# Placing rotated k and q heads from SBUF to SBUF, with a scratch only for the last sixteen q heads

**Profiler page.** How to read it: one execution, slowest core, us unless ns; L and a number is a source line. 1 busy time by engine, 2 the same in 40 slices (tenths; PEclk the granted TensorE clock), 3 DMA queues, 4 the chain that set the end, 5 groups by cost and what they waited for, 6 DMA issues and landing times. The chain is left out here.

```text
span 176.4 us, 3343 instructions; the slowest of 8 cores (175.3 to 176.4 us)
## 1 busy us (share of the span) xinstructions
PE 126.8 (72%) x1183; PEld 74.7 (42%) x1186; DVE 123.3 (70%) x301; ACT 118.4 (67%) x264; POOL 45.7 (26%) x141
## 2 busy tenths in 40 slices
PE   0000000397659899888899998989999899979891
PEld 0000000397648466744465554434343344424461
DVE  1999999999274475709996499472708867996721
ACT  3999998644351896789155698684964845988330
POOL 1000000000005000001156143262310358987830
PEclk9999999999996988888888888888888888888887
DMA  5899993000006998795034343048910000000002
GB/s 95 240 323 305 249 237 98 0 4 4 4 0 154 278 308 295 184 213 108 1 123 124 119 126 120 0 128 272 234 30 0 0 0 0 2 0 4 25 34 89
DMA packets 7743, 19.97 MB, mean 113 GB/s; under 512 B 880, under 2 KB 3888, under 8 KB 7248
## 3 DMA queue, kind: packets, MB, share of 16 engines
q1 hardware_dynamic: 6576, 15.58, 33.0%
q10 hardware_dynamic: 1152, 4.19, 8.0%
HBM read 18.25 MB, written 1.47 MB: 112 GB/s over the span
## 5 line engine op out<-in xcount | busy, mean ns | idle before, releaser
L535 PE MATMUL psK<-ssm_apart,ssm_v 128*32 128x32 f32 x384 | 11.9, 274 | 35.5 <-ACT ssm_apart L289 35.5
L1041 DVE TENSOR_REDUCE mx<-psP 128x2 f32<-128x512 f32 (+2 forms) x40 | 22.9, 604 | 12.3 <-PE psP L863 7.1
L535 PEld LDWEIGHTS psK<-ssm_apart,ssm_v 128*32 128x32 f32 x384 | 11.6, 192 | 35.7 <-issue 35.7
L1008 ACT ACTIVATE prob<-psS 128x512 f32<-128x512 f32 x32 | 18.7, 605 | 11.7 <-PE psS L890 11.4
L1159 ACT ACTIVATE w_signs<-w_stage 128x1024 bf16<-128x1024 f32 x16 | 16.9, 1054 | 4.6 <-PEq L767 3.2
L1118 POOL TENSOR_SCALAR_AFFINE_SELECT prob<-prob 128x256 f32<-128x256 f32 x32 | 13.0, 409 | 19.7 <-ACT prob L1008 19.1
L1165 ACT ACTIVATE w_stage<-w_stage 128x1024 f32<-128x1024 f32 x16 | 16.9, 1059 | 0.3
L760 PE MATMUL psP<-sb_wo,att 128*128 128x512 f32 (+1 forms) x32 | 14.1, 712 | 0.0
L678 POOL MEMSET ln_power<- 128x3 f32 x1 | 0.1, 101 | 50.9 <-POOLq L150 50.9
L289 ACT ACTIVATE ssm_apart<-ssm_w,consts 128x576 f32<-128x576 f32 (+2 forms) x10 | 7.7, 841 | 7.2 <-DVE ssm_w L495 7.2
L1109 POOL CAST mh<-mx 128x8 bf16<-128x8 f32 x8 | 1.5, 191 | 35.2 <-DVE mx L1041 35.2
(11 more groups left out here) (214 smaller groups left out, 325.2 us busy)
## 6 DMA issues: line engine op xcount, KB each, us to landing
w_stage<-in_w SPq DMA_DIRECT2D x8, 512.0 KB, 10.3
w_stage<-in_w ACTq DMA_DIRECT2D x8, 512.0 KB, 3.6
heads_q<-in_padding SPq DMA_DIRECT2D x1, 1920.0 KB, 21.6
sb_wq<-in_wq SPq DMA_DIRECT2D x1, 1024.0 KB, 9.3
sb_wo<-in_wo SPq DMA_DIRECT2D x1, 1024.0 KB, 14.1
b_rows<-in_b SPq DMA_DIRECT2D x1, 1024.0 KB, 7.0
rope<-in_rope SPq DMA_DIRECT2D x1, 640.0 KB, 7.3
q_rows<-rope_parts SPq DMA_DIRECT2D x4, 160.0 KB, 3.3
```

Of the source, the lines that this page charges most:

```text
L535: mm = nc.tensor.matmul(psK[bank][j * STEP:(j + 1) * STEP, row - first], V[:, part, :, h], apart[:, part, :, :, h], start=(part == 0), sto ...
L1008: nc.scalar.activation(prob[:, (g // 2) % 2, i % (2 * GQ), :], o[:, :], ACT.Exp, scale=DK ** -0.5).then_inc(s_exp, 1)
L1041: done(nc.vector.tensor_reduce(to, of, AX.X, ALU.max, negate=True), n)
```

**Timings so far.**

| what | before |
|---|---|
| time, median of 3 (lowest to highest) | 178.51 us (178.11 to 179.24) |
| the profiled execution: time, span of its slowest core | 178.11 us, 176.4 us |
| busy: PE, VectorE (DVE), ScalarE (ACT), GpSimd (POOL) | 126.8, 123.3, 118.4, 45.7 us |
| sign pass, size pass of a weight chunk (ACT, L1159, L1165) | 1.05, 1.06 us |
| stores of q parts (q_rows<-rope_parts), issue to landing | 3.3 us |
| loads of q (heads_q<-q_rows, 320 KB and 160 KB), issue to landing | 4.4, 5.0 us |
| granted TensorE clock from 62 us on | 0.81 to 0.84 |

**Task.**

```python
h = _L0_tok_ref(...)                       # state-space kernel, 192 rows of 512
h = jnp.concatenate([h, txt], axis=1)      # 320 rows
h = h + _L0_attn_ref(_layernorm(h), Wq, Wk, Wv, Wo)
h = h + _L0_ffn_ref(_layernorm(h), w1, b1, w2, b2)

# attention: 32 q heads, 8 k/v heads, 16 numbers a head
q = _rope(q)
k = _rope(k)
qg = q.reshape(B, HKV, G, S, dk)
scores = jnp.einsum('bhgqd,bhkd->bhgqk', qg, k) / jnp.sqrt(jnp.float32(dk))
attn = jax.nn.softmax(scores + mask, axis=-1)
out = jnp.einsum('bhgqk,bhkd->bhgqd', attn, v)
```

**Modification.** k and q heads 0 to 15 are written from `rope_parts` straight to their rows in SBUF, eight partitions of the target a transfer, 40 KB each. SyncE issues one copy of each part in the projection, ScalarE the second copy of the high parts; heads 8 to 15 are issued by SyncE at the start of the attention, in six transfers. Heads 16 to 31 still go through DRAM, one store a part, in a layout where a row of eight heads is contiguous; their four loads are issued behind the first rows of maxima. PE waits for k and heads 0 to 7 before group 0, for heads 8 to 15 before group 2, for the rest before group 4. The three filler products are gone, and the five weight chunks stand 3, 1, 1 before the cuts of the units instead of 2, 1, 2. The host arranges the columns of wq and wk and the rope table so that heads run fastest across the partitions.

```diff
@@ -83,7 +83,7 @@
     pair = np.arange(PAIRS, dtype=np.float32)
     theta = np.float32(1.0) / np.power(np.float32(10000.0), np.float32(2.0) * pair / np.float32(DK)).astype(np.float32)
     ang = (np.arange(SEQ, dtype=np.float32)[:, None] * theta[None, :]).astype(np.float32)
-    cos, sin = (np.tile(f(ang).astype(np.float32).T, (P // PAIRS, 1)) for f in (np.cos, np.sin))
+    cos, sin = (np.tile(np.repeat(f(ang).astype(np.float32).T, KV, axis=0), (2, 1)) for f in (np.cos, np.sin))
     rope = np.stack([cos, sin, sin, cos], axis=1)
     ident = np.eye(P, dtype=np.float32)
     i = np.arange(P)
@@ -121,7 +121,7 @@
     parts = lambda a: [modes(a[..., 0]), modes(a[..., 1])]
     shared = [log_dt, modes(L0_tok_inv_A_real), modes(L0_tok_A_imag)] + parts(arr(L0_tok_B_ri))
 
-    split = lambda w: np.ascontiguousarray(arr(w).reshape(KC, P, -1, PAIRS, 2).transpose(1, 0, 4, 2, 3).reshape(P, KC, 2, -1))
+    split = lambda w: np.ascontiguousarray(arr(w).reshape(KC, P, -1, KV, PAIRS, 2).transpose(1, 0, 5, 2, 4, 3).reshape(P, KC, 2, -1))
     blocks = lambda w, n: np.ascontiguousarray(arr(w).reshape(n, P, -1).transpose(1, 0, 2))
 
     by_groups = lambda w: arr(w).reshape(KC, 2, GQ, DK, D).transpose(0, 2, 1, 3, 4).reshape(D, D)
@@ -558,16 +558,17 @@
 
     ROWS = 3 * DK
 
-    def __init__(self, nc, sb, sem, k_rows, q_rows, padding):
+    def __init__(self, nc, sb, sem, scratch, padding):
         self.nc, self.padding = nc, padding
         self.q = sb("heads_q", [P, HEADS, SEQ], BF16)
         self.k = sb("heads_k", [P, KV, SEQ], BF16)
         self.s_fill = sem("s_heads_filled")
         self.s_in = [sem(f"s_heads_in{u}") for u in range(3)]
-        self.s_stored = [sem(f"s_parts_stored{u}") for u in range(3)]
-
-        self.rows = (KV * PAIRS, P, P)
-        self.scratch = [k_rows, q_rows[0:HEADS // 2], q_rows[HEADS // 2:HEADS]]
+
+        self.s_first, self.s_stored = sem("s_first_heads_in"), sem("s_parts_stored")
+        self.scratch = scratch
+        self.HIGH, self.LOW = ((0, DK), (0, 2 * DK), (0, 2 * DK)), ((2 * DK,), (DK,), (DK,))
+        self.PLACED = 6 * 16
 
     def fill(self, engine):
 
@@ -586,19 +587,27 @@
 
         self.parts = sb("rope_parts", [P, 3, 2, 2, SEQ], BF16)
 
-    def store_part(self, engine, u, part):
-
-        rows = self.scratch[u][:, part * DK:(part + 1) * DK, :].rearrange("h (c e) t -> h c (e t)", e=2)
-        engine.dma_start(rows, self.parts[0:self.rows[u], u, part].rearrange("p e t -> p (e t)")).then_inc(self.s_stored[u], 16)
-
-    def load(self, engine, u):
-
-        engine.wait_ge(self.s_stored[u], 32)
-        dst = self.k if u == 0 else self.q[:, (u - 1) * 16:u * 16]
-        rows = self.scratch[u].rearrange("h c t -> c h t")
-        both, high = (dst[DK:3 * DK], dst[0:DK]) if u == 0 else (dst[0:2 * DK], dst[2 * DK:3 * DK])
-        engine.dma_start(both, rows).then_inc(self.s_in[u], 16)
-        engine.dma_start(high, rows[0:DK]).then_inc(self.s_in[u], 16)
+    def place(self, engine, u, part, at, eight=0):
+
+        to, done = (self.k, self.s_in[0]) if u == 0 else (self.q, self.s_in[1] if eight else self.s_first)
+        rows = slice(eight * P // 2, (eight + 1) * P // 2)
+        for e in range(2):
+            row = at + e * PAIRS
+            engine.dma_start(to[row:row + PAIRS, eight * KV:(eight + 1) * KV, :], self.parts[rows, u, part, e, :]).then_inc(done, 16)
+
+    def store_part(self, engine, part):
+
+        rows = self.scratch[part].rearrange("e n c h t -> (n c h) e t")
+        engine.dma_start(rows, self.parts[:, 2, part]).then_inc(self.s_stored, 16)
+
+    def load(self, engine):
+
+        engine.wait_ge(self.s_stored, 32)
+        for n in range(2):
+            dst = self.q[:, (n + 2) * KV:(n + 3) * KV]
+            for at, parts in ((0, (0, 1)), (2 * DK, (0,))):
+                rows = self.scratch[parts[0]:parts[-1] + 1, :, n].rearrange("p e c h t -> (p e) c (h t)")
+                engine.dma_start(dst[at:at + DK * len(parts)].rearrange("r h t -> r (h t)"), rows).then_inc(self.s_in[2], 16)
 
 
 def project(nc, env, heads, X, signs):
@@ -635,10 +644,10 @@
             for u in range(len(UNITS)):
                 for part in range(2):
                     sp.wait_ge(s_lo if part else s_hi, 2 * u + 2)
-                    heads.store_part(sp, u, part)
-                if u == 1:
-                    heads.load(sp, 0)
-                    heads.load(sp, 1)
+                    if u < 2:
+                        heads.place(sp, u, part, (heads.LOW if part else heads.HIGH)[u][0])
+                    else:
+                        heads.store_part(sp, part)
 
 
         @block.vector
@@ -707,6 +716,10 @@
                 for eo in range(2):
                     act.wait_ge(s_rot, 2 * u + eo + 1)
                     nc.scalar.copy(parts[0:rows, u, 0, eo], rot[0:rows, u % 2, eo]).then_inc(s_hi, 1)
+                if u < 2:
+                    act.wait_ge(s_hi, 2 * u + 2)
+                    act.wait_ge(heads.s_fill, 48)
+                    heads.place(act, u, 0, heads.HIGH[u][1])
 
             nc.scalar.activation(warm[:, :], ident[:, 0:1], ACT.Exp)
             act.wait_ge(s_v, 1)
@@ -809,7 +822,6 @@
                 if g % 2:
                     tiles.append(("last", g // 2))
 
-        CLOCK = 3
         EVEN_WEIGHTED, ODD_WEIGHTED, ODD_PART, JOIN, IN_PLACE, INVERT, NORMALISE, PROJECT = 4, 0, 1, (1, 0), (1, 1), ((1, 2), (1, 3)), (1, 4), (0, 1, 2)
 
         TAIL = ["weighted", (1, 0), "in place", (1, 1), (2, 0), (3, 0)]
@@ -820,13 +832,18 @@
 
         @block.sync
         def _(sp):
-            heads.load(sp, 2)
+            for part in range(2):
+                for at in (heads.LOW if part else heads.HIGH)[1]:
+                    heads.place(sp, 1, part, at, eight=1)
             for g in range(KV):
 
                 sp.wait_ge(s_free, number[("turn", g)] + 1)
                 rows = q[R:RM, GQ * g:GQ * g + GQ]
                 sp.dma_start(rows[:, :, 0:2 * P], mT[:, g, :]).then_inc(s_mrow[g], 16)
                 sp.dma_start(rows[:, :, 2 * P:SEQ].rearrange("r (u e) t -> r u e t", e=2), mT2[:, g, :].rearrange("p (e t) -> p e t", e=2)).then_inc(s_mrow[g], 16)
+                if g == 0:
+
+                    heads.load(sp)
             b1_in, b2_in = env["bias_in"]
             sp.dma_start(env["b1"][:, :], b1_in.partition_broadcast(P)).then_inc(env["s_bias"], 16)
             sp.dma_start(env["b2"][:, :], b2_in.partition_broadcast(P)).then_inc(env["s_bias"], 16)
@@ -931,16 +948,17 @@
                 pe.wait_ge(s_odd, 2 * m + 2)
                 nc.tensor.matmul(psW[1][:, 0:SEQ], heads.swap[:, :], den[:, :], start=True, stop=True).then_inc(s_swap, 1)
 
-            for _ in range(CLOCK):
-                nc.tensor.matmul(psM[0][:, :], consts[:, 0:P], consts[:, 0:512], start=True, stop=True)
-            pe.wait_ge(heads.s_in[0], 32)
-            pe.wait_ge(heads.s_in[1], 32)
+            pe.wait_ge(heads.s_in[0], heads.PLACED)
+            pe.wait_ge(heads.s_first, heads.PLACED)
 
             for g in range(-AHEAD, KV):
                 m = g + AHEAD
+                if m == KV // 4:
+
+                    pe.wait_ge(heads.s_in[1], heads.PLACED)
                 if m == KV // 2:
 
-                    pe.wait_ge(heads.s_in[2], 32)
+                    pe.wait_ge(heads.s_in[2], 64)
                 for unit in range(UNITS):
                     if m < KV:
                         maxima(m, unit)
@@ -1134,7 +1152,7 @@
     RING = 8
     CHUNKS = 2 * D * INNER // (P * CHUNK)
 
-    DURING_PROJECTION, BEFORE_LAYERS = (2, 1, 2), 14
+    DURING_PROJECTION, BEFORE_LAYERS = (3, 1, 1), 14
 
     def __init__(self, nc, sb, sem, w1, w2):
         self.nc = nc
@@ -1652,7 +1670,7 @@
                 sp.dma_start(dst if len(w.shape) != len(dst.shape) else dst[tuple(slice(None) for _ in w.shape)], w).then_inc(env["s_attn_w"], 16)
 
         env["loads_early"], env["loads_late"] = loads_early, loads_late
-        heads = Heads(nc, sb, sem, nc.dram_tensor("k_rows", (KV, 2 * DK, SEQ), BF16).ap(), nc.dram_tensor("q_rows", (HEADS, 2 * DK, SEQ), BF16).ap(), padding)
+        heads = Heads(nc, sb, sem, nc.dram_tensor("q_rows", (2, 2, 2, PAIRS, KV, SEQ), BF16).ap(), padding)
         state_space(nc, env, ssm, X, heads)
         signs = Signs(nc, sb, sem, w1, w2)
         env["b1"], env["b2"], env["b1_halves"] = sb("b1_rows", [P, INNER]), sb("b2_rows", [P, D]), sb("b1_halves", [P, INNER // 2])
```

**Predicted.** It took PE's waits between q's rotation and the first maxima product as the bound: 3.24 us less of fillers, 0.7 back, 2.5 net, 0.3 allowed for waits; 178.5 - 2.2 = 176.3 us, range 175.0 to 178.4.

**Outcome.** Slower: a run takes 2.2% more time than it did.

| | before | changed |
|---|---|---|
| median (lowest to highest) | 178.47 us (178.11 to 179.24) | 182.38 us (182.07 to 183.44) |
| ratio, 95% interval | | 1.0216 (1.017 to 1.0262) |
| profiled execution: time, span of its slowest core | 178.11 us, 176.4 us | 182.07 us, 180.4 us |
| busy PE, DVE, ACT, POOL | 126.8, 123.3, 118.4, 45.7 us | 124.4, 123.5, 118.0, 45.5 us |

What follows compares the result with a forecast made beforehand.

Steps and rivals of the forecast that it cites:

- The bound at the start: Between q's rotation and the first maxima product: PE waits; round trip through DRAM ends at about 77 us, under the fillers.
- Start at 76.2 us instead of 78.73: First maxima products on PE: 3.24 us less of fillers, 0.7 us back for later block change, 2.5 us net gain.
- Second eight heads: Heads 8 to 15, six transfers behind the block change: issued to about 79.5 us, wanted at about 81.5, so room.
- Last sixteen heads: Loads behind the first rows of maxima: issued about 82 us, wanted about 86, after first scores; 0.3 us allowed for waits there.
- The other side: Strongest opposing case: last sixteen or second eight heads late, PE waits 2 to 3 us, start's gain given back, 179.0 us.
- Chances: For the whole kernel's time: faster by over 1% 0.61, within 1% 0.32, slower by over 1% 0.07.
- within 1%: Outcome for the whole kernel: time within 1% of the kernel before, chance 0.32.

**Why the prediction was wrong.**

The main cause of the 3.9 us: the four loads of the last sixteen q heads ran on four and two of the 16 DMA engines, since the new scratch layout gives them an outermost dimension of 4 and 2. The packets took 8.7 us (84.2 to 92.9) where PE wanted the data at 89.0, PE waited 4.5 us, and its granted clock then stood at 0.50 for 6.8 us. A load of 512 KB of weights ran between them and made it 8.7 instead of 7.1 us. With the layout of the scratch changed so that a load has 32 or 16 rows in one dimension (which splits its stores and moves two of them later), the packets took 3.1 us, no core waited, and the kernel took 177.0 us instead of 182.4.

- **The bound at the start.** The prediction saw PE held there by the block change and by the fillers that cover the round trip. Right: the first q heads were in at 76.2 to 77.8 us, 77.1 on the slowest core, under fillers that ended at 77.8 to 78.9. Removing the fillers alone still gained nothing (178.4 us beside 178.0): the slowest core's round trip ended at 78.4 us and its clock then stood at 0.50.
- **Start at 76.2 us instead of 78.73.** Right: 74.7 to 76.1 us on the eight cores, 2.2 us gained on the core that is the slowest after the change. Its first eight heads were in at 75.0 us, as forecast; ScalarE's issues took 0.73 us each instead of 0.5, but its last copy came 0.4 us later than on the same core before, where 0.6 was forecast.
- **Second eight heads: issued to about 79.5, wanted at 81.5, 0.3 us of wait.** Right: up to 79.8, and 0 to 0.6 us of wait.
- **Last sixteen heads: issued at about 82, wanted after the first scores, no wait beyond the 0.3 us.** This is the step that failed. The issues began at 82.7 us and took 2.6 us; with a landing of the kind before, 4 to 5 us from issue, the last load, issued at 84.7, would have been in at about 89 to 90, just about when PE wanted it (89.0). It landed at 93.0, 8 us behind its own issue. The prediction took the new loads, with longer contiguous rows, as no slower than the old ones and never looked at how their rows spread over the engines.
- **The other side.** The late arrival was named, with 2 to 3 us of wait and 179.0 us; it was 4.5 us, and the 2.1 us of lower clock behind the wait had no term. With PE kept busy by fillers through the wait the kernel took 180.8 us instead of 182.4, so that part is worth 1.6 us.
- **Chances.** With the loads repaired the kernel runs at 177.0 us, 0.8% below before (ratio 0.9917, 0.9848 to 0.9986), 0.7 us above the 176.3 forecast, and inside the "within 1%" that had 0.32. What is missing there lies at the start: the slowest core began at 77.0 us and its clock stood at 0.50 for 3.4 us right behind, as on six of the eight cores there; with the fillers none of the eight cores of the kernel before has such a stretch, and the sum had no term for it.

The two other causes do not explain the wait alone. Late issue: issued 1.6 us later than in the changed kernel (84.3 against 82.7), but over all engines, the loads caused no wait; issued 3.5 us earlier (79.2), on few engines, they held up the rows of maxima of group 0 and PE waited 2.6 to 3.5 us at the first scores (180.1 us). Contention with the weight load: real, 1.5 to 2 us of the wait, but without it the packets still took 7.1 us and PE waited 1.8 to 3.0 us (179.4 us). What that load would cost beside loads over 16 engines no run shows, since these were through before it came.

**What to carry to other kernels.**

When a layout is made for long contiguous runs, look at the outermost dimension of both sides of each transfer. Here loads with an outermost dimension of 4 and 2 had four and two end packets, with one of 32 and 16 they had 16, and four such loads issued in a row held about four engines together. Price a load that stands behind a deadline by the packets of its busiest engine times the time of one packet (0.20 us here, 0.39 with 16 engines at work), not by its bytes. A wait of PE that is not filled may need a second term, for the clock that follows it: it fell on all eight cores of the changed kernel, with waits of 3.3 to 4.7 us.

**What was not expected of the hardware.**

- A small transfer issued behind loads that hold few engines waits for them: the rows of maxima, 4 KB and 1 KB, issued at 81.9 and 82.6 us, were in at 88.7 us, behind 480 KB whose packets ended at 88.0.
- The clock fell in a gap of PE of 2.8 us (to 0.50 for 6.8 us, in the run with the loads issued ahead) as well as in that of 4.5 us, but not on two cores that waited 2.5 us in the run with the weight load issued later. The Trainium skill, page "TensorE: Matmul & The Clock Gate", section "HAM oscillation — how this bites in real kernels", tells of a wait for a DMA after which the array is throttled to the lower clock; the trace agrees, with 0.81 ahead of the wait and 0.50 behind it.
- The issue of a load over 16 engines took SyncE 0.42 us, that of the same rows over four or two 0.61 us; the shape of the transfer differs with it, and the runs don't separate the two.
